# One conditioned residual kernel: cond as a single row, LoRA's B turned by VectorE, A reordered by TensorE

## The diff under test

cond is loaded as one row of 16 values on one partition, and a matmul of a row of ones with it puts it on all 128 partitions in PSUM, from where VectorE selects and copies. B is loaded to 128 partitions with four neighbouring output rows together, and one VectorE transpose of 32x32 blocks turns it; for that the (expert, rank) index has another order, which A is given by a matmul with a permuted identity that GpSimd copies. VectorE makes A of row 0 scaled by cond, ScalarE that of row 1 (before: ScalarE and GpSimd). The difference of the top values and the index search stand behind row 0's matrix on VectorE. The bias is issued by GpSimd. The fillers at the start go from 35 to 16, with four behind the cond product and two ahead of row 0's LoRA product. The order of SyncE's loads is as before.

```diff
--- before.py
+++ after.py
@@ -57,8 +57,11 @@
-    BL = 2
-    Q = P // BL
+    E0 = 2
+    E2 = E // E0
+    OH = 4
+    OL = P // OH
...
-        b_nat = sb("b_nat", [Q, E, BL * R])
+        b_nat = sb("b_nat", [P, E0, OH, R])
...
+        cond_nat = sb("cond_nat", [1, B * E])
+        ones_row = sb("ones_row", [1, P])
...
-        bT_ps = misc_ps
+        a_ps = up_ps[1]
+        cond_ps = misc_ps
...
@@ -228,14 +236,15 @@
         TAIL_ORDER = (1, 0)
         HALVES = [slice(0, T // 2), slice(T // 2, T)]
 
-        BUSY_AT_START = 35 * P
+        BUSY_AT_START = 16 * P
 
         block = ctx.enter_context(nc.Block())
 
         @block.sync
         def _(sp):
             x_v = x.rearrange("b (p n) d -> b p n d", n=NT)
-            sp.dma_start(b_nat[:], lora_b.rearrange("e (q l) r -> q e (l r)", l=BL)).then_inc(lora_b_in, 16)
+            sp.dma_start(b_nat[:].rearrange("p e h r -> p e (h r)"),
+                         lora_b.rearrange("(e0 e2) (ol oh) r -> (e2 ol) e0 (oh r)", e0=E0, oh=OH)).then_inc(lora_b_in, 16)
             sp.dma_start(x_nat[:, 0], x_v[0]).then_inc(x_in[0], 16)
             sp.dma_start(w_raw[:, 0, 0], shared_gate).then_inc(w_in[0][0], 16)
             sp.dma_start(w_raw[:, 0, 1], shared_up).then_inc(w_in[0][1], 16)
@@ -278,9 +287,15 @@
         def _(pool):
             nc.gpsimd.memset(tiny[:], 0.0).then_inc(tiny_ready, 1)
             nc.gpsimd.memset(ident[:], 0.0).then_inc(ident_ready, 1)
+            nc.gpsimd.memset(ones_row[:], 1.0).then_inc(ones_ready, 1)
             pool.wait_ge(ident_ready, 1)
             nc.gpsimd.affine_select(out=ident[:], in_=ident[:], compare_op=ALU.not_equal, fill=1.0, base=0,
                                     pattern=[[-1, P]], channel_multiplier=1).then_inc(ident_ready, 1)
+            pool.dma_start(bias0[:], b_base.rearrange("(p a) -> p a", a=1)).then_inc(bias0_in, 16)
+
+            pool.wait_ge(ident_ready, 2)
+            nc.gpsimd.tensor_copy(order[:].rearrange("p (e2 e0 r) -> p e2 e0 r", e0=E0, r=R),
+                                  ident[:].rearrange("p (e0 e2 r) -> p e2 e0 r", e0=E0, r=R)).then_inc(order_ready, 1)
 
             def split_lo(ws, m):
                 pool.wait_ge(w_in[ws][m], 16)
@@ -295,10 +310,6 @@
                 nc.gpsimd.tensor_tensor(x1[:, b], x1_hi[:, b].bitcast(F32), x1_lo[:, b].bitcast(F32), ALU.add) \
                     .then_inc(x1_ready, 1)
 
-            pool.wait_ge(lora_a_in, 16)
-            pool.wait_ge(select_step, 4)
-            nc.gpsimd.tensor_tensor(a_w[:, 1], a_sb[:], lora_scale[:, 1:2].to_broadcast([P, D]), ALU.mult) \
-                .then_inc(a_w1_ready, 1)
             for m in range(3):
                 split_lo(0, m)
             for s in range(STEPS):
@@ -328,22 +339,21 @@
 
         @block.scalar
         def _(act):
-            act.dma_start(cond_row[:].rearrange("p b e -> p (b e)"),
-                          cond.rearrange("b e -> (b e)").partition_broadcast(P)).then_inc(condrow_in, 16)
+            act.dma_start(cond_nat[:], cond.rearrange("(a b) e -> a (b e)", a=1)).then_inc(cond_in, 16)
             act.dma_start(a_sb[:], lora_a.rearrange("e r c -> (e r) c")).then_inc(lora_a_in, 16)
             act.dma_start(wbase_sb[:], w_base).then_inc(wbase_in, 16)
-            act.dma_start(bias0[:], b_base.rearrange("(p a) -> p a", a=1)).then_inc(bias0_in, 16)
 
             act.wait_ge(tiny_ready, 1)
             nc.scalar.activation(tiny[:, 1:2], tiny[:, 0:1], ACT.Gelu_apprx_tanh)
 
-            act.wait_ge(lora_a_in, 16)
-            act.wait_ge(select_step, 4)
-            nc.scalar.activation(a_w[:, 0], a_sb[:], ACT.Copy, scale=lora_scale[:, 0:1]).then_inc(a_w0_ready, 1)
             for half in range(2):
                 ts = slice(half * T // 2, (half + 1) * T // 2)
                 act.wait_ge(xT_ps_ready, half + 1)
                 nc.scalar.activation(xT[:, ts], xT_ps[0][half][:, ts], ACT.Copy).then_inc(xT_ready, 1)
+            act.wait_ge(a_ps_ready, 1)
+            act.wait_ge(select_step, 4)
+            act.wait_ge(a_w0_ready, 1)
+            nc.scalar.activation(a_w[:, 1], a_ps[:, 0:P], ACT.Copy, scale=lora_scale[:, 1:2]).then_inc(a_w1_ready, 1)
 
             def w_split(s, m):
                 act.wait_ge(w_in[s][m], 16)
@@ -406,37 +416,41 @@
         def _(dve):
 
             dve.wait_ge(ident_ready, 2)
-            nc.vector.reduce_sum(own_group[:], ident[:].rearrange("p (a g o) -> p a g o", a=1, o=R), AX_X) \
+            nc.vector.reduce_sum(own_group[:, 0].rearrange("p (e0 e2) -> p e2 e0", e0=E0),
+                                 ident[:].rearrange("p (e2 e0 r) -> p e2 e0 r", e0=E0, r=R), AX_X) \
                 .then_inc(select_step, 1)
-            dve.wait_ge(condrow_in, 16)
             dve.wait_ge(select_step, 1)
-            nc.vector.tensor_tensor(cond_own[:], cond_row[:], own_group[:].to_broadcast([P, B, E]), ALU.mult) \
+            nc.vector.tensor_scalar(own_group[:], own_group[:], LORA_SCALING, None, ALU.mult).then_inc(select_step, 1)
+            cond_all = cond_ps[:, 0:B * E].rearrange("p (b e) -> p b e", b=B)
+            dve.wait_ge(cond_ps_ready, 1)
+            dve.wait_ge(select_step, 2)
+            nc.vector.tensor_tensor(cond_own[:], cond_all, own_group[:].to_broadcast([P, B, E]), ALU.mult) \
                 .then_inc(select_step, 1)
+            nc.vector.tensor_copy(cond_row[:], cond_all).then_inc(cond_row_ready, 1)
+            dve.wait_ge(select_step, 3)
+            nc.vector.reduce_sum(lora_scale[:], cond_own[:], AX_X).then_inc(select_step, 1)
+            dve.wait_ge(cond_row_ready, 1)
             for b in range(B):
                 nc.vector.max(top_val[:, b], cond_row[:, b]).then_inc(topk_step, 1)
-            dve.wait_ge(select_step, 2)
-            nc.vector.reduce_sum(cond_col[:], cond_own[:], AX_X).then_inc(select_step, 1)
+
+
+            dve.wait_ge(lora_b_in, 16)
+            nc.vector.transpose(bT[:].rearrange("p (l h) -> p h l", h=OH),
+                                b_nat[:].rearrange("p e h r -> p h e r")).then_inc(bT_ready, 1)
+            dve.wait_ge(a_ps_ready, 1)
+            dve.wait_ge(select_step, 4)
+            nc.vector.tensor_scalar(a_w[:, 0], a_ps[:, 0:P], lora_scale[:, 0:1], None, ALU.mult).then_inc(a_w0_ready, 1)
+
+            def layer0_weight(b):
+                dve.wait_ge(w0_ps_ready, b + 1)
+                nc.vector.tensor_tensor(w0_eff[:, b], w0_ps[b][:, 0:P], ident[:], ALU.add).then_inc(w0_ready, 1)
+
+            layer0_weight(0)
             dve.wait_ge(topk_step, B)
             nc.vector.tensor_tensor(top_dif[:], top_val[:, :, 1:2], top_val[:, :, 0:1], ALU.subtract) \
                 .then_inc(topk_step, 1)
-            dve.wait_ge(select_step, 3)
-            nc.vector.tensor_scalar(lora_scale[:], cond_col[:], LORA_SCALING, None, ALU.mult).then_inc(select_step, 1)
-
-
-            dve.wait_ge(lora_b_in, 16)
-            nc.vector.tensor_copy(b_lr[:], b_nat[:].rearrange("q e (l r) -> q l e r", l=BL)).then_inc(b_lr_ready, 1)
             for b in range(B):
                 nc.vector.max_index(top_idx[:, b], top_val[:, b], cond_row[:, b]).then_inc(topk_step, 1)
-
-            dve.wait_ge(bT_ps_ready, 1)
-            nc.vector.tensor_copy(bT[:].rearrange("p (q l) -> p l q", l=BL),
-                                  bT_ps[:, 0:P].rearrange("p (l q) -> p l q", l=BL)).then_inc(bT_ready, 1)
-
-            def layer0_weight(b):
-                dve.wait_ge(w0_ps_ready, b + 1)
-                nc.vector.tensor_tensor(w0_eff[:, b], w0_ps[b][:, 0:P], ident[:], ALU.add).then_inc(w0_ready, 1)
-
-            layer0_weight(0)
 
             def w_upper(m):
                 dve.wait_ge(w_in[0][m], 16)
@@ -581,6 +595,9 @@
 
             def layer0_base(b):
                 pe.wait_ge(wbase_in, 16)
+                if b == 1:
+
+                    pe.wait_ge(cond_row_ready, 1)
                 mm(w0_ps[b][:, 0:P], wbase_sb[:], ident[:], start=True, stop=False)
 
             def layer0_lora(b):
@@ -607,15 +624,19 @@
                 mm(bank[:], w0_hi[:], xT_lo[:], start=False, stop=True).then_inc(x1_ps_ready, 1)
 
             keep_busy(BUSY_AT_START)
+
+            pe.wait_ge(ones_ready, 1)
+            pe.wait_ge(cond_in, 16)
+            mm(cond_ps[:, 0:B * E], ones_row[:], cond_nat[:], start=True, stop=True).then_inc(cond_ps_ready, 1)
+            keep_busy(4 * P)
             pe.wait_ge(ident_ready, 2)
-            pe.wait_ge(b_lr_ready, 1)
-            for l in range(BL):
-                last = nc.tensor.transpose(bT_ps[:, l * Q:(l + 1) * Q], b_lr[:, l].rearrange("q e r -> q (e r)"),
-                                           ident[0:Q, 0:Q])
-            last.then_inc(bT_ps_ready, 1)
             transpose_x(0, range(0, NT // 2))
+            pe.wait_ge(order_ready, 1)
+            pe.wait_ge(lora_a_in, 16)
+            mm(a_ps[:, 0:P], order[:], a_sb[:], start=True, stop=True).then_inc(a_ps_ready, 1)
             transpose_x(0, range(NT // 2, NT))
             layer0_base(0)
+            keep_busy(2 * P)
```

(42 more changed lines are left out.)

## What the kernel has to compute

```python
def layer0(x, w, W_base, b_base, As, Bs):      # x [2,512,128], w = cond [2,8]
    out = einsum('btc,oc->bto', x, W_base) + b_base
    h = einsum('btc,erc->bter', x, As)         # As [8,16,128]
    lora = einsum('bter,eor,be->bto', h, Bs, w)  # Bs [8,128,16]
    return out + lora * 2.0
def layer1(x, cond, ...):                      # top 2 of 8 experts by softmax(cond),
    ...                                        # plus one shared expert: gelu(x G) * (x U) @ D
def layer2(x, y, weight, mask, bias):          # layer 3 is the same
    w_bot = einsum('bg,got->bot', y, weight * mask)
    return einsum('bnt,bot->bno', x, w_bot) + bias
x = x + layer0(x, cond, ...); x = x + layer1(x, cond, ...)
x = x + layer2(x, cond, ...); x = x + layer3(x, cond, ...)
```

## Where the time went without the edit

| | before |
|---|---|
| time, median of 3 runs | 67.28 us (67.16 to 67.33) |
| profiled execution, its own time | 67.91 us |
| span of the profiled execution | 65.9 us |
| TensorE busy | 61.7 us (94%) |
| VectorE busy | 48.6 us (74%) |
| ScalarE busy | 37.6 us (57%) |
| GpSimd busy | 25.4 us (39%) |
| share of the chain that ended last: TensorE, DMA, VectorE | 83%, 6%, 5% |
| time to landing: B, x (median of 2), shared gate, shared up | 3.6, 4.9, 5.4, 5.6 us |
| time to landing: cond, A, base weight, bias | 2.7, 3.4, 3.8, 5.5 us |
| DMA packets, of them under 512 B | 8708, 1408 |

### Its profile

One profiled execution on the slowest core, in us unless ns is written; L12 is line 12 of the kernel. 1 busy time (PEld: TensorE's weight loads), 2 busy tenths in 40 slices (PEclk: granted clock), 3 DMA queues, 4 the chain that ended last, 5 costly groups with the idle time before them and its releaser, 6 DMA issues.

```text
span 65.9 us, 1126 instructions
## 1 busy us (share of the span) xinstructions
PE 61.7 (94%) x309; PEld 51.3 (78%) x309; DVE 48.6 (74%) x97; ACT 37.6 (57%) x73; POOL 25.4 (39%) x28
## 2 busy tenths in 40 slices
PE   5989989999999999999999999999999999999830
PEld 5978768888888888888888888888888888888520
DVE  0161498777699587399999979979899945949650
ACT  0374336699987973997778664456644665160200
POOL 4010079558758676877555950000007000000400
PEclk9999999999999999999999999999999999999999
DMA  0797999999999300000000000000000000000224
GB/s 0 97 235 222 376 318 346 347 291 288 296 340 319 121 2 0 0 10 0 0 0 0 0 0 0 0 10 0 0 0 0 0 0 0 0 0 0 80 97 142
DMA packets 8708, 6.48 MB, mean 98 GB/s; under 512 B 1408, under 2 KB 7168, under 8 KB 8704
## 3 DMA queue, kind: packets, MB, share of 16 engines
q1 hardware_dynamic: 7984, 6.16, 32.0%
q10 hardware_dynamic: 720, 0.27, 1.8%
HBM read 5.91 MB, written 0.52 MB: 98 GB/s over the span
## 4 chain that ended last, share of the span: by engine, by line
PE 83%; DMA 6%; DVE 5%; issue 1%; ACT 1%; DVEq 0%; ACTq 0%
PE up_ps L642 9%; PE gate_ps L645 8%; PE up_ps L645 8%; PE up_ps L648 8%; PE acc_ps L659 8%; PE acc_ps L661 8%; PE acc_ps L658 8%; PE gate_ps L642 8%; PE gate_ps L648 8%; DMA b_nat<-in_L_cond_Bs 6%; DVE w_hi L443 1%; PE gate_ps L579 1%; DVE out_sb L516 1%; PE up_ps L596 1%; PE up_ps L684 1%
## 5 line engine op out<-in xcount | busy, mean ns | idle before, releaser
L288 POOL TENSOR_TENSOR w_lo<-w_raw,w_hi 128x512 fp32r<-128x512 f32 x15 | 19.3, 1292 | 11.4 <-ACT w_hi L350 7.9
L377 ACT ACTIVATE gelu_g<-gate_ps 128x512 f32<-128x512 f32 x24 | 14.3, 598 | 15.1 <-PE gate_ps L648 14.4
L510 DVE TENSOR_TENSOR h_lo<-up_ps,h_hi 128x512 fp32r<-128x512 f32 x23 | 15.7, 682 | 0.2
L502 DVE SCALAR_TENSOR_TENSOR up_ps<-up_ps,route_w,gelu_g 128x512 f32<-128x512 f32 x15 | 11.4, 758 | 5.5 <-PE up_ps L648 5.2
L370 ACT ACTIVATE h_hi<-up_ps 128x512 fp32r<-128x512 f32 x23 | 13.7, 595 | 0.6 <-DVE up_ps L500 0.6
L642 PE MATMUL up_ps<-x_hi,w_hi 128*128 128x512 f32 x24 | 9.3, 395 | 0.3 <-DVE w_hi L443 0.3
L658 PE MATMUL acc_ps<-h_hi,w_hi 128*128 128x512 f32 x23 | 9.4, 409 | 0.0
L645 PE MATMUL gate_ps<-x_hi,w_lo 128*128 128x512 f32 x24 | 9.2, 390 | 0.0
L648 PE MATMUL up_ps<-x_lo,w_hi 128*128 128x512 f32 x24 | 9.2, 390 | 0.0
L645 PE MATMUL up_ps<-x_hi,w_lo 128*128 128x512 f32 x24 | 9.2, 390 | 0.0
L661 PE MATMUL acc_ps<-h_lo,w_hi 128*128 128x512 f32 x23 | 9.0, 390 | 0.0
(11 more groups left out here) (104 smaller groups left out, 77.8 us busy)
## 6 DMA issues: line engine op xcount, KB each, us to landing
w_raw<-in_L_cond_skill_gate SPq DMA_DIRECT2D x4, 256.0 KB, 4.4
w_raw<-in_L_cond_skill_up SPq DMA_DIRECT2D x4, 256.0 KB, 4.8
w_raw<-in_L_cond_skill_down SPq DMA_DIRECT2D x4, 256.0 KB, 5.2
gw<-in_L_cond_weight SPq DMA_DIRECT2D x2, 512.0 KB, 6.4
x_nat<-in_x SPq DMA_DIRECT2D x2, 256.0 KB, 4.9
out<-out_sb SPq DMA_DIRECT2D x3, 128.0 KB, 1.7
w_raw<-in_L_cond_shared_gate SPq DMA_DIRECT2D x1, 256.0 KB, 5.4
w_raw<-in_L_cond_shared_up SPq DMA_DIRECT2D x1, 256.0 KB, 5.6
```

The lines of the kernel that those rows point to most:

```text
L288: nc.gpsimd.tensor_tensor(w_lo[:, ws, m], w_raw[:, ws, m], w_hi[:, ws, m].bitcast(F32), ALU.subtract).then_inc(w_lo_ready, 1)
L377: nc.scalar.activation(gelu_g[:, s % GELUS], gate_ps[s % GATES][:], ACT.Gelu_apprx_tanh) \
L502: nc.vector.scalar_tensor_tensor(up[:], up[:], route_w[:, b, k - 1:k], gelu_g[:, s % GELUS], ALU.mult, ALU.mult).then_inc(h_ready, 1)
L510: nc.vector.tensor_tensor(h_lo[:, s % H_SLOTS], up_ps[s % UPS][:], h_hi[:, s % H_SLOTS].bitcast(F32), ALU.subtract).then_inc(h_lo_ready, 1)
```

## Measured

Slower: a run takes 2.4% more time than it did.

| | changed |
|---|---|
| time, median | 68.96 us (68.63 to 69.42, 4 runs), where the kernel before took 67.31 us (67.16 to 67.71, 4 runs) |
| ratio | 1.0243, 95% interval 1.0186 to 1.0300 |
| profiled execution, its own time; its span | 68.91 us; 66.7 us |
| TensorE, VectorE, ScalarE, GpSimd busy | 62.1, 48.4, 37.7, 26.1 us |
| DMA packets, of them under 512 B | 8199, 899 |

The change made the kernel slower by 1.65 us. The ratios here leave out executions over 1.5% above the fastest of the same kernel, for instance 3 of the 39 later executions of the kernel before, which took about 69.0 us.

The account below looks back on a forecast made before the run. The start, until about 9.75 us, was taken to bound the kernel. The mean of 0.2 us (row 0's product) and 0.5 us (first cast), taken as 0.4 us, gave 67.28 to 66.88 us, range 66.3 to 67.6.

Parts of the forecast that it names:

- the start bounds the kernel: Until about 9.75 us TensorE waits for loads and short steps; a shift there should reach the end almost whole.
- x and the shared gate would land 0.6 us sooner: Loads at the start: small pieces were read as taking the time, so both land 0.6 us sooner.
- the first cast: VectorE's cast at 7.56 us, tied to the shared gate's load; forecast 0.5 us sooner despite top-k steps before it.
- the mean of this shift and that of row 0's product: Casts share VectorE, so the saving was the mean of 0.5 us and 0.2 us, given as 0.4 us.
- the change adds 0.4 us on TensorE: Added on TensorE's path: A's reordering product at 0.22 us and two filler matmuls at most that; 0.4 us together.
- row 0's product moves 0.2 us ahead: Row 0's product on TensorE: loads 0.6 us sooner, with 0.4 us of work added, start it 0.2 us sooner.
- a gain of 0.4 us: Whole kernel: the predicted saving, from 67.28 to 66.88 us.
- The strongest way to a slower kernel: Fixed latency keeps x and gate from landing sooner, 0.4 us stays on TensorE's path: 67.7 us; chance of slower 0.22.
- slack covers the later expert loads: Expert loads start some 2 us later, which their slack was expected to cover.

## Afterwards

### Why the prediction was wrong

The prediction was 66.88 us, and the change measured 68.96 (67.31 before). The main cause of the measured outcome is TensorE's clock: with 16 and 4 fillers in the place of 35, and a wait of 0.97 us for x behind them, the fp32 128x128 products of layer 0 started 0.43 us apart and not 0.22, up to the clock's rise at 9.19 us (5.80 and 3.60 us in two traces of the kernel before). The kernel before with nothing changed but 16 fillers took 68.77 us, 1.0202 times its time with 35 (1.0147 to 1.0258); the changed kernel with 30 fillers in one stretch took 67.66 us, 1.0028 times the time of the kernel before (0.9993 to 1.0063).

- That the start bounds the kernel and a shift of it reaches the end whole: right. In ten traces the span was the start of the second shared weight's first product plus 56.0 to 56.1 us.
- That x and the shared gate would land 0.6 us sooner, by fewer small pieces: right, though not by small pieces alone: x was also issued 0.28 us sooner (1.26 against 1.54), as B's load before it took the queue 0.45 us and not 0.73. The transposes began 0.58 us sooner (4.70 against 5.28). The gate, landing 4.1 us after its issue at 1.76, came at about 5.9 us, against 7.56: 1.7 us sooner. But the first cast, forecast 0.5 us sooner, was at 7.99 us, 0.43 us later, behind row 0's matrix and the top-k steps on VectorE: the load was no longer what it waited for. Nor was the mean of this shift and that of row 0's product a measure of the gain: from 4.70 us until behind the second weight's first product the chain ran through TensorE's work alone.
- That the change adds 0.4 us on TensorE, at 0.22 us for a 128x128 product: this is the step that failed. From the start of the transposes to row 0's product it took 3.12 us (4.70 to 7.82), against 1.72 before (5.28 to 7.00): 1.40 us more. The price came from rows measured at the higher clock. And of the fillers only the two ahead of the LoRA product were counted, as added work; the cut of the 35 at the start was put at nothing without a reason, though they had kept TensorE working from 0.78 to 4.67 us. With most of them gone the price doubled, for the new product and for every old one on the path: with the fillers cut alone, and nothing else of the change, the same stretch took 2.40 us (5.54 to 7.94). At the higher clock throughout, with 35 fillers in one stretch, it took 2.07 us (5.14 to 7.21), against 1.49 (5.41 to 6.90) in a second trace of the kernel before: even there the added steps cost 0.58 us and not 0.4.
- That row 0's product moves 0.2 us ahead: it came 0.8 us later (7.82 against 7.00). Even with 30 fillers in one stretch it did not move ahead: 7.01 us, against 6.90 in a second trace of the kernel before. There the 0.7 us gained on x went to the reordering of A, to slow first transposes (the clock rose at 5.40 us), and to A's way through TensorE and VectorE to the LoRA product. So a gain of 0.4 us did not come from this change even with the fillers restored; the interval above leaves no room for it in that arrangement.
- The strongest way to a slower kernel, x landing no sooner: it didn't happen. The way that did happen, the clock, was not among those named.
- That slack covers the later expert loads: right. The first is issued at 9.03 us and not 5.95, 3.1 us later where some 2 were expected, the DMA engines stand idle from 8 to 10 us, and the distance from the second weight's first product to the end is 56.0 us as before.

"TensorE: Matmul & The Clock Gate" of the Trainium skill, in the section "What's actually happening", says that the default state is the throttled one and that activity releases it. The traces agree for the most part: in the kernel before, where TensorE worked without a break from 0.78 to 4.67 us, the clock rose at 5.80 us and the products took 0.22 us from 6.01 on, and where it idled 2.19 us ahead of B's turn, with the same program else, the clock rose at 8.52 us and they took 0.43 until then. But in one execution with the unbroken start the rise came only at 9.36 us.

### What to carry to other kernels

Filler matmuls at the start of a program are not idle work to be trimmed when a load gets faster: before cutting them, read from the start-to-start distance of equal products when TensorE goes to its higher level, and price every product on the path at both. Fill the time up to the first real work without a gap; here that made an early rise likely, not certain. Whether one stretch of fillers does better than one broken by a small product is not shown here: with 30 fillers either way the times were 1.0028 and 1.0051 times that of the kernel before, with overlapping intervals (0.9993 to 1.0063, 1.0001 to 1.0101). And when a load leaves the chain, follow the chain to what takes its place: here some 0.7 us of earlier landing were used up by the extra steps that bought them.

### What the runs showed of the hardware

The moment of the clock's rise differs between executions of one program: by the traces' clock records it came at 5.80 and at 3.60 us in two executions of the kernel before, both with 35 unbroken fillers. The kernel before with 16 more fillers behind its last product has the same start as the kernel before, yet its profiled execution, one of 4 in 10 near 69 us, shows this timeline:

```profile
6.30 0.64 PE L584 MATMUL up_ps<-ident,wbase_sb 128*128 128x128 f32 x2
...
6.73 0.63 PE L589 MATMUL up_ps<-bT,a_w 128*128 128x128 f32 x2
...
7.80 1.17 PE L596 MATMUL up_ps<-xT,w_eff 128*128 128x256 f32 x2
```

Again 0.43 us apart, with unbroken fillers ahead, a rise at 9.36 us and a span of 66.8 us. So a late rise can come with the kernel before's start too. That it made the 3 of 39 executions of the kernel before near 69.0 us, and the 2 of 10 of the change with 30 fillers, is likely but not shown, as there is no trace of those. With few fillers it was the rule: 8 of 8 executions at 68.6 us or more, the change and the kernel before with 16 fillers taken together, with rises at 9.19 and 8.52 us in their traces.

The profile's granted clock read 1.00 in stretches where the distance of the products shows half of that, because the trace's clock records begin only with the rise (9.19 us in the changed kernel) and the time ahead of the first one is counted as full speed. In "TensorE: Matmul & The Clock Gate" of the Trainium skill, the section "Seeing it yourself" warns that the recorded clock events should not be fully trusted on their own. Here the records themselves agree with the products, 0.43 us apart ahead of the rise and 0.22 behind it; what misleads is the time that no record covers.

A load of the bias issued by GpSimd landed after 4.3 us, and after 4.4 us issued last of four on ScalarE's queue, the rest of the kernel being the same. But time less span (the device's time less the profiler's span) is 2.12 to 2.21 us in the executions of the changed kernel and 2.02 to 2.07 with the bias back on ScalarE's queue: some 0.1 us outside what the span shows.
